# Softmax sums from ones beside the values and from pre-added exponentials, in an audio tower of three attention stages

## What was changed

Last attention: the 16 spare columns of each value block hold ones in place of zeros, so that one multiplication gives values and sums side by side, and the matmuls with the matrix of ones are gone. The even unit's result goes into bank `o`, the odd unit's into bank `d`. ScalarE copies the even unit's bank twice, each time scaled by a 0/1 column (`keep`), VectorE adds the odd unit's halves (`join`, two instructions) and swaps halves of 16 partitions in the sums with a shuffle (`swap`). For the last query tile of this attention the causal mask is no longer added by a TensorE matmul but by VectorE, in a fused add-and-minimum that replaces its maximum. Layers 0 and 1: GpSimd adds the exponentials of key tile 1 to those of tile 0 in place once tile 0 has been used (`pa`), and the ones matrix meets two blocks in place of three. The scheduler has the new steps, three `S` banks in place of two, two `T` banks in place of three, and `PACE` 15 in place of 10, so that the static order is another throughout.

```diff
-BANKS = {"S": 2, "T": 3, "o": 1, "d": 1, "g": 3}
+BANKS = {"S": 3, "T": 2, "o": 1, "d": 1, "g": 4}
...
-PACE = {0: 10, 1: 10, FIN: 10}
+PACE = {0: 15, 1: 15, FIN: 15}
...
                 if fin:
                     e = [add(("cz", U, kt), "pool", .64, e)]
-                pv = add(("pv", U, kt), "pe", n / 300 + .03, e + v, pv, mode="cols",
-                         take=[("bank", ("o", two)), ("bank", ("d", two))] if first and kt == 0 else [],
-                         drop=[("pt", (U, kt))] + ([("V", J)] if (g, kt) == (G - 1, NT - 1) else []))
-            if final:
-                k = g // 2 if fin else g
-                add(("sums", J, k), "act", .95, [("pv", U, NT - 1)], take=[("rd", (J, k))], drop=[("bank", ("d", two))])
+                last = not fin and kt == NT - 1
+                if last:
+                    e.append(add(("pa", U), "pool", pool_us(4 * T), [("pv", U, 0)] + raised, drop=[("pt", (U, 1))]))
+                raised = e
+                pv = add(("pv", U, kt), "pe", n / 600 * (3 if last else 1) + .03, e + v, pv, mode="cols",
+                         take=[("bank", ("od"[g % 2 if fin else last], two))] if kt == 0 or last else [],
+                         drop=([("pt", (U, kt))] if fin or kt else []) + ([("pt", (U, 0))] if last else []) + ([("V", J)] if (g, kt) == (G - 1, NT - 1) else []))
+            k = g // 2 if fin else g
+            if fin and g % 2 == 0:
+                add(("keep", J, k), "act", 2 * act_us(T), [("pv", U, NT - 1)], take=[("rd", (J, k)), ("rt", ("n", J, k))],
+                    drop=[("bank", ("o", two))])
+            elif fin:
+                add(("join", J, k), "dve", 2 * dve_us(T), [("pv", U, NT - 1), ("keep", J, k)], drop=[("bank", ("d", two))])
+                add(("swap", J, k), "dve", dve_us(T) + .1, [("join", J, k)])
...
-            return [("o_full", was)]
+            U, kt = was
+            if U[0][0] == FIN:
+                return [("o_full", was)]
+
+            return [("o_full", (U, kt or NT - 1))] + ([("summed", (U,))] if kt == 1 else [])
...
+                    hide = p == FIN and w > 1
                     for x in range(w):
                         mm = pe.matmul(bank(*k)[0:TT, cols * x:cols * (x + 1)],
                                        q_st[n][0:MROW, j + x, TT * i:TT * i + TT], k_st[n][0:MROW, j + x, 0:cols],
-                                       start=x == 0, stop=p != FIN)
-                    if p == FIN:
-                        q0 = TT * i // 2 * 2
+                                       start=x == 0, stop=not hide)
+                    if hide:
+                        q0, at_ = TT * i // 2 * 2, T - TT - i % 2
                         mm = pe.matmul(bank(*k)[0:TT, 0:w * cols].rearrange("p (x n) -> p x n", x=w)[:, :, q0:q0 + TT + 1],
-                                       unit_r[0:TT, 0:TT], mask_r[0:TT, i % 2, None, :].to_broadcast([TT, w, TT + 1]),
+                                       unit_r[0:TT, 0:TT], mask_r[0:TT, None, at_:at_ + TT + 1].to_broadcast([TT, w, TT + 1]),
                                        start=False, stop=True)
...
-                    two = (J, g // 2) if p == FIN else U
-                    first, final = (g % 2 == 0, g % 2 == 1) if p == FIN else (True, True)
+
+
+                    two, into = ((J, g // 2), "od"[g % 2]) if p == FIN else (U, "o")
                     q0 = TT * kt if p == FIN else 0
                     src = pt[SLOT["pt", (U, kt)]]
                     if kt == 0:
                         for i in range(NT):
                             if due := new("vf_done" if p == FIN else "v_done", (J, i)):
                                 pe.wait_ge(*due)
-                        if first:
-                            if due := new(*bank_read("o", two)):
-                                pe.wait_ge(*due)
-                            if due := new(*bank_read("d", two)):
-                                pe.wait_ge(*due)
+                        if due := new(*bank_read(into, two)):
+                            pe.wait_ge(*due)
                     for j in range(4):
                         col = 512 * kt + 256 * (g % 2) + 128 * (g // 2) if p == FIN else D * kt + 128 * g
-                        pe.matmul(bank("o", two)[32 * j:32 * j + 32, q0:T],
-                                  vs[SLOT["V", J]][0:TT, col + 32 * j:col + 32 * j + 32], src[0:TT, j, q0:T],
-                                  start=first and kt == 0, stop=final and kt == NT - 1)
-                    for j in range(4):
-                        mm = pe.matmul(bank("d", two)[32 * j:32 * j + 32, q0:T],
-                                       ones_pv[0:TT, 1 + g % 2 if p == FIN else 0, :], src[0:TT, j, q0:T],
-                                       start=first and kt == 0, stop=final and kt == NT - 1)
+                        mm = pe.matmul(bank(into, two)[32 * j:32 * j + 32, q0:T],
+                                       vs[SLOT["V", J]][0:TT, col + 32 * j:col + 32 * j + 32], src[0:TT, j, q0:T],
+                                       start=kt == 0, stop=kt == NT - 1)
+                    if p != FIN and kt == NT - 1:
+
+                        if due := new(*bank_read("d", two)):
+                            pe.wait_ge(*due)
+                        for j in range(4):
+                            pe.matmul(bank("d", two)[32 * j:32 * j + 32, 0:T], ones_pv[0:TT, 0:32], src[0:TT, j, 0:T],
+                                      start=True, stop=False)
+                        if due := new("summed", (U,)):
+                            pe.wait_ge(*due)
+                        src = pt[SLOT["pt", (U, 0)]]
+                        for j in range(4):
+                            mm = pe.matmul(bank("d", two)[32 * j:32 * j + 32, 0:T], ones_pv[0:TT, 0:32], src[0:TT, j, 0:T],
+                                           start=False, stop=True)
...
+                if kind == "keep":
+                    J, x = at
+                    if due := new("o_full", ((J, 2 * x), NT - 1)):
+                        act.wait_ge(*due)
+                    if BEFORE["rd", at] is not None:
+                        if due := new("r_done", ("n", *BEFORE["rd", at])):
+                            act.wait_ge(*due)
+                    act.activation(rden[SLOT["rd", at]][:], bank("o", at)[:, 0:T], ACT.Copy, scale=second_half
+                                   ).then_inc(sems["kept"], 1)
+                    if due := new(*rt_read(("n", J, x))):
+                        act.wait_ge(*due)
+                    act.activation(rt[SLOT["rt", ("n", J, x)]][:, 0:T], bank("o", at)[:, 0:T], ACT.Copy, scale=first_half
...
+                if kind == "join":
+
+                    J, x = at
+                    if due := new("kept", at):
+                        dve.wait_ge(*due)
+                    if due := new("o_full", ((J, 2 * x + 1), NT - 1)):
+                        dve.wait_ge(*due)
+                    for to, half in ((rden[SLOT["rd", at]][:], first_half), (rt[SLOT["rt", ("n", J, x)]][:, 0:T], second_half)):
+                        dve.scalar_tensor_tensor(out=to, in0=bank("d", at)[:, 0:T], scalar=half, in1=to, op0=ALU.mult,
+                                                 op1=ALU.add).then_inc(sems["joined"], 1)
+                if kind == "swap":
+                    t = rden[SLOT["rd", at]][:]
+                    if due := new("joined", (at, 0)):
+                        dve.wait_ge(*due)
+                    dve.stream_shuffle(t, t, [(y + 16) % 32 for y in range(32)]).then_inc(sems["joined"], 1)
...
+                    if U[0][0] == FIN and w == 1:
+                        dve.tensor_tensor_reduce(
+                            out=bank("S", *at)[0:TT, 0:T], accum_out=nmx[n][0:TT, 4 * i + j:4 * i + j + 1],
+                            in0=bank("S", *at)[0:TT, 0:T], in1=mask_r[0:TT, 0:T].bitcast(F32), scale=-1.0, scalar=3e38,
+                            op0=ALU.add, op1=ALU.min).then_inc(sems["s_max"], 1)
+                        continue
...
-                        pool.memset(v_view(J)[:, :, r, :, 1 - r, :], 0.0).then_inc(sems["v_zero"], 1)
+                        pool.memset(v_view(J)[:, :, r, :, 1 - r, :], 1.0).then_inc(sems["v_one"], 1)
...
+                if kind == "pa":
+                    U = k[1]
+                    if due := new("o_full", (U, 0)):
+                        pool.wait_ge(*due)
+                    for j in range(4):
+                        if due := new("exp", (U, 1, j)):
+                            pool.wait_ge(*due)
+                    one, two = (pt[SLOT["pt", (U, kt)]][0:TT, :, 0:T] for kt in range(2))
+                    pool.tensor_tensor(one, one, two, ALU.add).then_inc(sems["summed"], 1)
```

More of the change, by code:

```diff
@@ L58 @@
 WAT["exp"] = ([R1, R3], NE * D, 128)
[L61 removed]
+V_B1, V_G1, V_H1, V_G2, V_H2, V_BQ, V_F1, V_HALF = 0, 4, 8, 12, 16, 20, 28, 30
 R_BV, R_B2, R_BO, R_F2 = 0, 2, 3, 5
@@ L229, in network @@
                     k = "S", U, j, i
```

(75 more changed lines are left out.)

13 lines of the change are left out of this document (7 added, 6 removed).

## What the kernel has to compute

```python
# layers 0 and 1, H = 8, DK = 32
scores = jnp.einsum('bhqd,bhkd->bhqk', q, k_) * DK ** (-0.5)
attn = jax.nn.softmax(scores, axis=-1)
o = jnp.einsum('bhqk,bhkd->bhqd', attn, v)
...
# last attention, H = 16, D = 16
scores = jnp.einsum('bhqd,bhkd->bhqk', q, k) * scale
scores = scores + alibi_bias(H, L)[None]      # -inf above the diagonal
attn = jax.nn.softmax(scores, axis=-1)
ctx = jnp.einsum('bhqk,bhkd->bhqd', attn, v)
```

## The kernel as it stood

| | |
|---|---|
| median of 3 runs | 2234.58 us (2228.29 to 2238.73) |
| profiled execution | 2235.16 us, span 2233.4 us |
| mean granted TensorE clock | 0.957 of full |
| TensorE matmuls busy | 2068.2 us, 93% |
| VectorE busy | 1472.1 us, 66% |
| ScalarE busy | 1197.6 us, 54% |
| GpSimd busy | 630.0 us, 28% |
| DMA | mean 119 GB/s |

### One profiled run, no edit

One profiled execution on the slowest core, in us unless ns is written; L12 is line 12 of the kernel. 1 busy time (PEld: TensorE's weight loads), 2 busy tenths in 40 slices (PEclk: granted clock), 3 DMA queues, 4 the chain that ended last, 5 costly groups with the idle time before them and its releaser, 6 DMA issues.

```text
span 2233.4 us, 41962 instructions
## 1 busy us (share of the span) xinstructions
PE 2068.2 (93%) x15894; PEld 1561.9 (70%) x15894; DVE 1472.1 (66%) x3511; ACT 1197.6 (54%) x2668; POOL 630.0 (28%) x649
## 2 busy tenths in 40 slices
PE   4899999999998999999999899999999999888777
PEld 4777777777776676666666677777777777666455
DVE  5667767767778477777776665656655665765456
ACT  2366565555554666565665565655666566332322
POOL 2312223223321121121111122222222222144666
PEclk9999999999999899999999999999999999898788
DMA  3553443344355427644545555555565555235342
GB/s 112 144 142 97 133 118 84 91 131 112 102 136 147 125 78 202 156 132 119 160 123 136 122 116 132 104 115 111 117 124 112 111 121 122 48 77 126 110 129 82
DMA packets 117280, 265.87 MB, mean 119 GB/s; under 512 B 19609, under 2 KB 79770, under 8 KB 117065
## 3 DMA queue, kind: packets, MB, share of 16 engines
q1 hardware_dynamic: 108137, 238.09, 43.4%
q0 software_dynamic: 8944, 25.11, 3.9%
HBM read 163.17 MB, written 103.42 MB: 119 GB/s over the span
## 4 chain that ended last, share of the span: by engine, by line
PE 71%; DMA 10%; DVE 7%; issue 4%; POOL 3%; ACT 3%; SPq 1%; POOLq 0%; DVEq 0%; ACTq 0%
PE ps L976 26%; PE ps L1119 11%; PE ps L1149 10%; PE ps L1084 9%; PE ps L1153 8%; DMA qk_st<-ali 3%; DVE const L1597 3%; DMA xres<-xkeep 2%; PE ps L1051 2%; PE ps L1089 2%; PE ps L1106 1%; SPq L905 1%; POOL stage L1831 1%; DMA out_dram<-stage,const 1%; ACT qk_st L1357 1%
## 5 line engine op out<-in xcount | busy, mean ns | idle before, releaser
L1597 DVE TENSOR_REDUCE const<-ps 125x1 f32<-125x375 f32 (+2 forms) x1216 | 644.6, 561 | 268.2 <-PE ps L1089 162.7
L1370 ACT ACTIVATE stage<-ps 125x375 f32<-125x375 f32 (+1 forms) x1216 | 543.6, 502 | 309.8 <-PE ps L1119 302.0
L1084 PE MATMUL ps<-qk_st 96*125 96x376 f32 (+2 forms) x1536 | 428.5, 346 | 27.7 <-DMA qk_st<-ali 13.7
L1119 PE MATMUL ps<-qk_st 100*125 100x376 f32 (+2 forms) x1536 | 408.0, 344 | 13.3 <-ACT qk_st L1357 5.9
L1084 PEld LDWEIGHTS ps<-qk_st 96*125 96x125 f32 x1536 | 261.7, 192 | 128.6 <-issue 65.2
L1119 PEld LDWEIGHTS ps<-qk_st 100*125 100x125 f32 x1536 | 254.5, 192 | 97.5 <-issue 46.5
L1149 PE MATMUL ps<-stage,vs 125*32 125x375 f32 (+2 forms) x3072 | 289.2, 449 | 13.2 <-POOL stage L1849 10.3
L1153 PE MATMUL ps<-stage,const 125*32 125x375 f32 (+2 forms) x3072 | 280.3, 437 | 0.0
L976 PE MATMUL ps<-a_hi,w_lo 128*128 128x376 f32 (+2 forms) x608 | 212.0, 349 | 33.6 <-DVE w_lo L1451 23.6
L1357 ACT CAST qk_st<-ps 4x750 fp32r<-4x750 f32 x256 | 189.5, 776 | 87.9 <-PE ps L1106 85.0
L1794 POOL TENSOR_TENSOR a_lo<-rt,a_hi 128x375 fp32r<-128x375 f32 x96 | 95.1, 990 | 465.9 <-ACT a_hi L1308 465.6
(11 more groups left out here) (135 smaller groups left out, 3371.9 us busy)
## 6 DMA issues: line engine op xcount, KB each, us to landing
qk_st<-scr SPq DMA_DIRECT2D x192, 376.0 KB
scr<-b_hi SPq DMA_DIRECT2D x192, 188.0 KB, 2.0
scr<-b_lo SPq DMA_DIRECT2D x192, 188.0 KB, 2.2
qk_st<-scr SPq DMA_DIRECT2D x192, 188.0 KB
xkeep<-xres SPq DMA_DIRECT2D x32, 384.0 KB
xres<-xkeep SPq DMA_DIRECT2D x32, 384.0 KB, 3.2
hn<-xT_dram SPq DMA_DIRECT2D x16, 375.0 KB, 5.4
keep<-hn SPq DMA_DIRECT2D x12, 360.0 KB
```

Of the source, the lines that this page charges most:

```text
L1084: mm = pe.matmul(bank(*k)[0:TT, cols * x:cols * (x + 1)], q_st[n][0:MROW, j + x, TT * i:TT * i + TT], k_st[n][0:MROW, j + x, 0:cols], star ...
L1119: mm = pe.matmul(bank(*k)[0:TT, (TP - q0) * x:(TP - q0) * (x + 1)], k_st[n][0:MROW + 4, j + x, TT * kt:TT * kt + TT], q_st[n][0:MROW + 4, ...
L1370: act.activation(pt[SLOT["pt", (U, kt)]][0:TT, j:j + w, q0:T], src[:, :, q0 % 2:q0 % 2 + T - q0], ACT.Exp, scale=SCALE[p]).then_inc(sems[" ...
L1597: dve.tensor_reduce(nmx[n][0:TT, 4 * i + j:4 * i + j + w], bank("S", *at)[0:TT, 0:w * cols].rearrange("p (x n) -> p x n", x=w)[:, :, 0:n_] ...
```

## Measured

Faster: a run takes 6.0% less time than it did.

The kernel with the change takes 2100.56 us (median of 4 runs, 2094.22 to 2108.77) against 2235.51 us for the kernel before (again the median of 4): a ratio of 0.9403, 95% interval 0.9361 to 0.9444, so about 135 us less. It lies in the predicted range, 14 us under the predicted 2115 us.

The account below looks back on a forecast made before the run. TensorE was taken to bound the kernel where the change acts. Of 231 us removed from it, about half, 120 us, was to reach the end, giving 2115 us, range 2045 to 2190.

Parts of the forecast that it names:

- TensorE bounds the kernel where the change acts: Layers 0 and 1 and last attention: matmuls busy 243 and 244 of 250 us, so removed matmul time shortens the end.
- 231 us of TensorE removed: Ones matmuls: 119 us in the last attention, 54 in layers 0 and 1; last tile's mask matmul: 58 more.
- Half of it lost to balance with VectorE, the start and the tail: Whole kernel: of 231 us removed about half, 120 us, reaches the end; VectorE's new work, waits, start and tail take the rest.
- VectorE's new work in the last attention: Last attention: 52 us of added instructions and some 40 us for fused ones, about 90 us, bringing VectorE level with TensorE.
- GpSimd's add should hide behind other samples: Layers 0 and 1: 64 adds of 3.6 us, 229 us, hidden on an engine busy 47 of 250 us.
- layers 0 and 1 pass on most of their 54 us: Layers 0 and 1: one ones block in three goes, 54 us, most of which should reach the end.
- The way to come out slower: Add holds two of four stage buffers longer, 3.6 us open in 64 units, 229 us; near 2260 us; chance of slower 0.07.
- The looser packing with a lower clock: Part of the slower case: with looser packing TensorE's clock drops as in the tail, where it fell to 0.82.

## Afterwards

### Why the prediction held, and which of its steps did not

**The main cause.** The last attention no longer multiplies by a matrix of ones, since the ones stand in the spare columns of the values. With only these sums put back as they were the kernel took 2186.4 us in place of 2100.6: 86 us of the 135. The wider spacing of the samples gives 48 us with no operation changed (2189.0 against 2236.7 us). The last tile's mask on VectorE gives about 25 us (2125.6 us with it put back), and GpSimd's pre-add gives nothing (2089.2 us without it). These four sum to 148 where 135 were measured: the order is planned anew for each kernel, so the parts do not add up exactly, and the runs of the kernel after alone spread over 15 us.

**TensorE bounds the kernel where the change acts: held in the last attention, less so in layers 0 and 1.** In the last attention it was busy 244 of 250 us before and 246 after. In layers 0 and 1 it fell from 243 to 240, and between 400 and 700 us of the kernel after it was busy only 282 of 300 us, because VectorE held it up.

**231 us of TensorE removed: this step failed.** It summed the busy time of groups by line: 119 and 54 us of ones matmuls and 58 of masks. Matmuls follow each other before the one ahead has ended, so the groups overlap. A set of four ones matmuls 375 wide is shown as 0.81 us and holds the next set back by 0.63; a mask matmul is shown as 0.22 and holds its successor back by 0.06. By starts an estimated 139 us were removed: 84, 40 and 15. TensorE's busy time, the union of all, fell by 136 us, but new bank limits and spacing alone, with every matmul kept, already lowered it by 44. The Trainium skill, Perfetto Trace Analysis, section Identifying the Most-Contended Engine, calls TensorE's matmul busy share no good measure of how close a kernel is to its roofline, because pipelined matmuls look smaller in the trace. The runs agree that the share is a poor measure: with only the new spacing, 4% more matmuls (7233 for 6939) fitted in the same 1000 us at the same 970 us busy.

**Half of it lost to balance with VectorE, the start and the tail: this step failed.** The prediction let VectorE's new work in the last attention, about 90 us, draw level with TensorE. Its sizes were about right: the fused mask and minimum cost 565 ns and 140 ns for reading its accumulator, 167 ns above the plain maximum's 538 and so 43 us; join and swap cost 597, 596 and 613 ns, 58 us. But the expected loss did not come. TensorE's windows stayed full, and the new sums gave 86 us where the starts of the matmuls give 84. What was lost was lost in layers 0 and 1. The 139 us of removed matmuls and the 48 us of the spacing make 187, of which 135 reached the end; with the pre-add cut to 4 elements 190 did (2236.1 to 2045.8 us).

**GpSimd's add should hide behind other samples, and layers 0 and 1 pass on most of their 54 us: this step failed.** The add's length was well sized (3.6 us forecast, 3417 ns measured), GpSimd had room, and no engine waited for the add's result, but the add stops VectorE. While it runs, the layer norm's normalising instruction stands still: its median is 408 ns, but 16 of them took 3.3 to 4.7 us, each of them beside an add, and the mean is 684 ns where the kernel before has 434. In one place two of them took 4.31 us and ended 0.16 us after the add did; TensorE then sat idle for 2.33 us behind them, and its granted clock was 0.53 for the next 7 us. With the add cut to 4 elements and nothing else changed, the kernel took 2045.8 us, 55 us less, nearly all of it won in layers 0 and 1 (54 of 62 us in the profiled executions). The clock carries a part: from 250 to 1250 us TensorE spent 72 us at the lower of its two levels in the kernel after and 17 with the short add. So the pre-add saves an estimated 40 us of matmuls and costs 55, and the last attention began at 1268 us, against 1229 without the pre-add.
The Trainium skill, SBUF — State Buffer, section Who interferes with whom, says that a VectorE `tensor_scalar` in a two-port mode and a GpSimd instruction exclude each other from a shared port pair for a whole instruction, whichever comes second waiting, while `tensor_reduce` never contends. The rows agree: `TENSOR_SCALAR` on `hn` went from 434 to 684 ns, and the 375-wide `TENSOR_REDUCE` stayed at 540 and 538 ns.

**The way to come out slower, the add's 3.6 us standing open in each of 64 units (229 us) because it holds stage buffers longer: did not occur.** In the profile of the kernel after no wait of any engine ended on the add. The looser packing with a lower clock, named beside it, did come in layers 0 and 1, through VectorE's stalls.

**The new order was given no term: a step left out.** It gives 48 us. The spacing alone carries the gain, and the bank limits alone cost 2% (2282.7 us). What exactly the old spacing held up stays open in the main. Score matmuls 376 wide that follow one another start 0.18 us apart by their median with the new spacing and 0.25 before, and what follows all 1024 of them starts 23 us sooner in sum. DMA's share of the chain that ended last went from 10% to 7% with the new spacing and to 16% with the new bank limits alone, which points to transfers between samples but was not isolated.

**Why the number was right all the same.** By luck: 231 halved is near 120, and the measured terms are 86 for the sums, 48 for the spacing, 25 for the mask and −11 for the pre-add. The removal was overstated, the halving for a loss in the last attention stood in for a loss in layers 0 and 1, and the gain from the order was not seen. These errors offset each other.

### What to carry to other kernels

Price a matmul group by the distance between starts in the timeline, with its neighbours, and not by its busy time; here a TensorE that was busy 97% of a window still took 4% more matmuls in a better order. Before GpSimd gets a long instruction, list VectorE's instructions between SBUF operands that can run beside it: here 3.4 us adds in 64 places cost more than the matmuls that they saved, in part because the TensorE that waited for VectorE then ran at a lower clock. Where a static order comes with a change, time the order alone first.

### What was not expected of the hardware

- VectorE's `TENSOR_SCALAR` from SBUF to SBUF (125x256) stood still for the whole of a 3.4 us GpSimd add: about 3.46 us in most such places against a median of 408 ns. The longest, 4730 ns, stood beside an add and the shorter GpSimd instructions before and behind it.
- Behind such a stall the granted TensorE clock fell to its lower level, 1.2 GHz, for 3 to 7 us, in six such places between 416 and 639 us. In the last of them TensorE had been busy 2.85 of the 5 us before the fall.
- Four fp32 matmuls of 32 output columns each, on the four column groups, take 0.63 us start to start at 375 wide, 0.45 at 250 and 0.24 at 125. A 126-wide matmul with its own weights, among 376-wide ones, adds 0.06 us (its successor starts 0.06 us behind it).
- VectorE's fused add and minimum with an accumulator is two instructions in the trace, 565 and 140 ns, where the plain 375-wide maximum is one of 538 ns.
